# A transformer layer with sparse experts: plain gathers added by VectorE, and another order of the opening

## The edit

The gathers no longer add in memory: each of the 32 writes into the free tiles of `xs`, three groups of eight gathers at a time, and VectorE adds each group to `resid` in two instructions. The last of these adds stands behind the epilogue. TensorE begins with 40 dummy matmuls of ones. The moments and variances of all groups come ahead of VectorE's reading of Q and K of group 0; ScalarE normalises groups 1 to 3 between its parts of the split; Q and K of group 1 are computed in the prologue and V of group 0 later. `rope` has two buffers. SyncE alone writes and loads the parts of the first sequence, which it shared with ScalarE. Routing starts 2 steps, placing 3 steps and scattering one block earlier; splits move; the expert stages begin 2 steps later, gathers one block later. ScalarE reads a step's banks ahead of its copy of PV.

```diff
--- before.py
+++ after.py
@@ -42,43 +42,32 @@
 OUTS = 3
 
 FIRST, LAST = -LEAD, NBLK + 1
-FIRST_SHARED, FIRST_SPARSE = 0, 46
+FIRST_SHARED, FIRST_SPARSE = 0, 48
+WARM = 40
 XRING = 7
 XW = C + 1
-PICKED = 8
+PICKED = 3
 
 SCRATCH_ORDER = ((0, 2), (1, 0), (0, 1), (1, 1), (0, 0), (1, 2))
 SPLIT_STAGES = 5
 PART_STAGES = (1, 3, 4)
 SPLIT_BLOCK = {
-    (1, 0, 0): -3, (1, 1, 0): -2, (1, 0, 1): 2, (1, 1, 1): 2,
-    (2, 0, 0): 5, (2, 1, 0): 5, (2, 0, 1): 10, (2, 1, 1): 10,
-    (3, 0, 0): 14, (3, 1, 0): 15, (3, 0, 1): 17, (3, 1, 1): 18,
+    (1, 0, 0): -4, (1, 1, 0): -4, (1, 0, 1): -3, (1, 1, 1): -3,
+    (2, 0, 0): 6, (2, 1, 0): 6, (2, 0, 1): 10, (2, 1, 1): 10,
+    (3, 0, 0): 13, (3, 1, 0): 14, (3, 0, 1): 16, (3, 1, 1): 17,
 }
-RESIDUAL_BLOCK = {11: 0, 12: 1, 13: 2, 16: 3}
-SCRATCH_BLOCK = {2: -1, 3: 4, 4: 7, 5: 12, 6: 16, 7: 19}
+RESIDUAL_BLOCK = {11: 0, 12: 1, 13: 2, 15: 3}
+SCRATCH_BLOCK = {2: -1, 3: 1, 4: 8, 5: 12, 6: 16, 7: 19}
 ROUTE_STAGES = 12
 PLACE_STAGES = 7
-ROUTE_STEP = -14
-PLACE_STEP = -5
-SORTED_LEAD, STORED_LAG = 5, 12
-SCATTER_BLOCK = -1
+ROUTE_STEP = -16
+PLACE_STEP = -8
+SORTED_LEAD, STORED_LAG = 4, 12
+SCATTER_BLOCK = -2
 SCATTERS = 4
-GATHER_BLOCK = 20
-GATHERS = 4
-BETWEEN = 4
-GATHER_TILES = tuple(range(NT - NTB, NT)) + tuple(range(NT - NTB))
-
-
-def gather_order():
-
-    order = []
-    for n in range(NT + BETWEEN):
-        if n < NT:
-            order.append((n, 0))
-        if n >= BETWEEN:
-            order.append((n - BETWEEN, 1))
-    return order
+GATHER_BLOCK = 21
+ADD_STEPS = (113, 117, 125)
+GATHER_GROUPS = (G - 1,) + tuple(range(G - 1))
 
 
 def sparse_step(j):
@@ -100,9 +89,9 @@
         put("H", g, (step + 3) // 4, (step + 3) % 4)
     for h in range(2 * B):
         put("M", h, (8 * h - 6) // 4, (8 * h - 6) % 4)
-    for g, blk in ((1, 0), (2, 8), (3, 16)):
+    for g, blk in ((0, -3), (1, 0), (2, 8), (3, 16)):
         put("V", g, blk, 3)
-    for g, blk in ((1, -4), (2, 2), (3, 12)):
+    for g, blk in ((2, 2), (3, 12)):
         put("Q0", g, blk, 0)
         put("Q1", g, blk, 2)
         put("K0", g, blk + 1, 0)
@@ -122,7 +111,7 @@
 
 
 PROLOGUE = (("X", 0), ("Q0", 0), ("Q1", 0), ("K0", 0), ("K1", 0), ("X", 1), ("X", 2), ("X", 3), ("GATE", 0),
-            ("V", 0))
+            ("Q0", 1), ("Q1", 1), ("K0", 1), ("K1", 1))
 EPILOGUE = (("T2", B - 1), ("O1", B - 1))
 PLAN = plan()
 
@@ -212,7 +201,7 @@
         xw = sb("xw", [P, G, NTB, XW])
         resid = sb("resid", [P, G, NTB, C])
         xT = sb("xT", [P, G, GT])
-        rope = sb("rope", [P, 2, 2, GT])
+        rope = sb("rope", [P, 2, 2, 2, GT])
         rest = sb("rest", [P, 2, GT])
         parts = sb("parts", [P, 2, PARTS, GT], bf16)
         q_hat = sb("q_hat", [P, 2, H // 2, T], bf16)
@@ -279,8 +268,7 @@
         xs_ld = [sem(f"xs_ld{j}") for j in range(XRING)]
         th_ready, th_scaled, hid_weighed = sem("th_ready"), sem("th_scaled"), sem("hid_weighed")
         ys_done = [sem(f"ys_done{k}") for k in range(OUTS)]
-        first_added = [sem(f"first_added{k}") for k in range(PICKED)]
-        both_added = [sem(f"both_added{g}") for g in range(G)]
+        gathered, picked_added = [sem(f"gathered{k}") for k in range(PICKED)], sem("picked_added")
         out_done = sem("out_done")
         dve_step, pool_step = sem("dve_step"), sem("pool_step")
         block = ctx.enter_context(nc.Block())
@@ -318,9 +306,9 @@
 
 
             cols = slice(slot * T, (slot + 1) * T)
-            whole, left, part = rope[:, w, 0, cols], rest[:, w, cols], [parts[:, w, k, cols] for k in range(PARTS)]
+            whole, left, part = rope[:, g % 2, w, 0, cols], rest[:, w, cols], [parts[:, w, k, cols] for k in range(PARTS)]
             if stage == 0:
-                return engine.tensor_tensor(whole, whole, rope[:, w, 1, cols], ALU.add)
+                return engine.tensor_tensor(whole, whole, rope[:, g % 2, w, 1, cols], ALU.add)
             if stage == 1:
                 if g:
                     queue.wait_ge(scratch_done[slot], 16 * WRITES * g)
@@ -357,11 +345,10 @@
                 if b:
                     sp.wait_ge(parts_done[slot], 2 * PARTS * (g + 1))
                 for at, (w, run) in enumerate(SCRATCH_ORDER):
-                    if b or w == 0:
-                        if not b:
-                            sp.wait_ge(parts_done[0], at + 1)
-                        dram, parted = scratch_run(b, w, run)
-                        sp.dma_start(dram, parted).then_inc(scratch_done[slot], 16)
+                    if not b:
+                        sp.wait_ge(parts_done[0], at + 1)
+                    dram, parted = scratch_run(b, w, run)
+                    sp.dma_start(dram, parted).then_inc(scratch_done[slot], 16)
 
             def load_hats(h):
                 sp.wait_ge(scratch_done[(h // 2) % 2], 16 * WRITES * (h // 4 + 1))
@@ -370,7 +357,7 @@
                 else:
                     sp.wait_ge(s2_ready, 2 * NQ * (h - 3))
                 for r in range(2):
-                    for w in range(1 if h < 2 else 2):
+                    for w in range(2):
                         hat, dram = hat_rows(h, w, r)
                         sp.dma_start(hat, dram).then_inc(hat_ld[h % 4], 16)
 
@@ -419,9 +406,10 @@
                         store_sorted(j)
                 if (4 * blk + i + 5) % 8 == 0 and 0 <= 4 * blk + i + 5 < 16 * B:
                     load_max((4 * blk + i + 5) // 8)
-            for g in range(G - 1):
-                sp.wait_ge(both_added[g], 16 * NTB)
-                sp.dma_start(out[g], resid[:, g]).then_inc(out_done, 16)
+            for at, g in enumerate(GATHER_GROUPS):
+                if g < G - 1:
+                    sp.wait_ge(picked_added, TOPK * (at + 1))
+                    sp.dma_start(out[g], resid[:, g]).then_inc(out_done, 16)
             last = resid[:, G - 1]
             for s in range(GB):
                 emptied(sp, ("O1", GB * (G - 1) + s))
@@ -597,6 +585,9 @@
                 if s == SB - 1:
                     last.then_inc(pv_done, 1)
 
+            pe.wait_ge(consts_ready, 1)
+            for n in range(WARM):
+                nc.tensor.matmul(PV[:, 0:P], ones_sb[:], ones_sb[:], start=True, stop=True)
             for kind, n in PROLOGUE:
                 fill(kind, n)
             for blk, i in steps():
@@ -693,31 +684,19 @@
             nc.scalar.activation(std[:, 0], veps[:, 0], ACT.Sqrt).then_inc(std_ready, 1)
             normalise(0)
             read("X", 0)
+            act.wait_ge(stats_ready, 2)
+            nc.scalar.activation(std[:, 1:], veps[:, 1:], ACT.Sqrt).then_inc(std_ready, 1)
             for w in range(2):
+                normalise(w + 1)
                 act.wait_ge(rope_added, w + 1)
-                nc.scalar.activation(parts[:, w, 0, 0:T], rope[:, w, 0, 0:T], ACT.Copy).then_inc(parts_done[0], 1)
+                nc.scalar.activation(parts[:, w, 0, 0:T], rope[:, 0, w, 0, 0:T], ACT.Copy).then_inc(parts_done[0], 1)
             for w in range(2):
                 act.wait_ge(rest_ready, w + 1)
                 nc.scalar.activation(parts[:, w, 1, 0:T], rest[:, w, 0:T], ACT.Copy).then_inc(parts_done[0], 1)
-            for at, (w, run) in enumerate(SCRATCH_ORDER):
-                if w == 1:
-                    act.wait_ge(parts_done[0], at + 1)
-                    dram, parted = scratch_run(0, w, run)
-                    act.dma_start(dram, parted).then_inc(scratch_done[0], 16)
-            act.wait_ge(stats_ready, 2)
-            nc.scalar.activation(std[:, 1:], veps[:, 1:], ACT.Sqrt).then_inc(std_ready, 1)
-            for g in range(1, G):
-                normalise(g)
+            normalise(3)
             for g in range(1, G):
                 read("X", g)
-            act.wait_ge(scratch_done[0], 16 * WRITES)
-            act.wait_ge(hat_zeroed, 2)
-            for h in range(2):
-                for r in range(2):
-                    hat, dram = hat_rows(h, 1, r)
-                    act.dma_start(hat, dram).then_inc(hat_ld[h], 16)
             read("GATE", 0)
-            read("V", 0)
             act.dma_start(wgu_sb[:], wgu).then_inc(ld_up, 16)
             act.wait_ge(wd_zeroed, 1)
             for z in range(2):
@@ -742,14 +721,14 @@
             for blk, i in steps():
                 if blk == 1 and i == 0:
                     halve_shared()
+                for kind, n in items_before(blk, i):
+                    read(kind, n)
                 if i == 2 and blk >= 1 and blk % QB == 0:
                     b = blk // QB - 1
                     act.wait_ge(pv_done, QB * (b + 1))
                     if b:
                         filled(act, ("T1", b - 1))
                     nc.scalar.activation(pv_sb[:].rearrange("p a t -> p (a t)"), PV[:], ACT.Copy).then_inc(pv_copied, 1)
-                for kind, n in items_before(blk, i):
-                    read(kind, n)
                 if 0 <= blk < NBLK:
                     exponentials(blk * NQ + i)
             for kind, n in EPILOGUE:
@@ -895,10 +874,11 @@
```

(70 more changed lines are left out.)

## What the kernel has to compute

```python
def reference(x, Wqkv, bqkv, Wout, bout, gate_w, gate_b, shared_wg, shared_wu, shared_wd,
              experts_wg, experts_wu, experts_wd):
    xn = layernorm(x)                                   # over the 128 columns, no scale or bias
    q, k, v = split(xn @ Wqkv + bqkv)                   # [B, 16, 256, 8] each
    q, k = q * cos + rotate_half(q) * sin, k * cos + rotate_half(k) * sin
    probs = softmax(einsum('bhtd,bhsd->bhts', q, k) / sqrt(8))
    attn = einsum('bhts,bhsd->bhtd', probs, v)          # heads side by side: [B, 256, 128]
    a = attn @ Wout + bout
    values, chosen = top_k(sigmoid(xn @ gate_w + gate_b), k=2)
    values = values / sum(values)
    mlp = lambda wg, wu, wd: (silu(xn @ wg) * (xn @ wu)) @ wd
    experts = sum over the two chosen e of values[e] * mlp(experts_w*[e])
    return x + a + xn + mlp(shared_w*) + experts
```

## Baseline

| | |
|---|---|
| Time, median of 3 runs | 274.93 us (273.77 to 275.19) |
| The profiled execution's own time | 273.73 us |
| Its span, first to last instruction | 271.9 us |
| Mean granted TensorE clock | 0.859 |
| Busy: PE / DVE / ACT / POOL | 206.1 / 151.6 / 123.6 / 151.0 us |
| Chain that ended last, by engine | POOL 35%, PE 34%, issue 14%, DVE 9% |
| Its largest lines | the gathers (line 1078) 16%, the scatters (line 1054) 12% |

### Its profile

The page is one execution under the profiler, slowest core; times in us unless marked ns, Lnnn a source line. Parts: engine busy times, 40 slices in busy tenths (PEclk is TensorE's granted clock), DMA queues, the critical chain, the costliest instruction groups (busy, mean ns, idle before and its releaser), DMA issues.

```text
span 271.9 us, 4723 instructions
## 1 busy us (share of the span) xinstructions
PE 206.1 (76%) x1603; PEld 128.7 (47%) x1603; DVE 151.6 (56%) x374; ACT 123.6 (45%) x256; POOL 151.0 (56%) x172
## 2 busy tenths in 40 slices
PE   0543997376895999992999999899999999875000
PEld 0211782034652654661466787778774455334000
DVE  5184018989474788771577656465658886201000
ACT  1315610012542477742355676765676775762000
POOL 9763003234788778789206455515004888888881
PEclk9995559565598999998699999999999999998555
DMA  7995849212130182644081547614445533324333
GB/s 236 320 256 173 225 76 287 46 49 82 57 103 8 50 233 72 188 127 118 9 236 49 162 136 199 171 55 124 134 134 132 98 41 40 38 34 77 38 69 96
DMA packets 50913, 32.48 MB, mean 119 GB/s; under 512 B 4542, under 2 KB 48830, under 8 KB 50622
## 3 DMA queue, kind: packets, MB, share of 16 engines
q1 hardware_dynamic: 40522, 20.87, 27.5%
q10 hardware_dynamic: 4736, 7.10, 9.3%
q0 software_dynamic: 5632, 4.21, 8.8%
HBM read 16.21 MB, written 15.77 MB: 118 GB/s over the span
## 4 chain that ended last, share of the span: by engine, by line
POOL 35%; PE 34%; issue 14%; DVE 9%; DMA 3%; ACT 2%; POOLq 1%; SPq 0%; DVEq 0%; ACTq 0%
POOL resid L1078 16%; POOL x_sorted L1054 12%; PE PV L593 5%; PE Fc L474 3%; PE Fb L458 2%; PE S2b L579 2%; DMA x_sb<-in_x 2%; PE Fa L505 2%; DVE mx L973 2%; DVE rope L901 2%; PE S1b L565 2%; PE Fb L521 2%; PE S1a L565 2%; PE S2a L579 2%; POOL rope L323 2%
## 5 line engine op out<-in xcount | busy, mean ns | idle before, releaser
L973 DVE TENSOR_REDUCE mx<-S1a 128x2 f32<-128x512 f32 x64 | 44.1, 689 | 32.8 <-PE S1a L565 32.5
L1078 POOL DMA_INDIRECT resid<-y_sorted,slot_of x32 | 49.4, 1544 | 21.9 <-DMA y_sorted<-ys 12.5
L739 ACT ACTIVATE probs<-S2b 128x512 f32<-128x512 f32 x64 | 38.0, 594 | 28.4 <-PE S2b L579 27.8
L739 ACT ACTIVATE probs<-S2a 128x512 f32<-128x512 f32 x64 | 38.2, 597 | 23.0 <-PE S2a L579 22.8
L973 DVE TENSOR_REDUCE mx<-S1b 128x2 f32<-128x512 f32 x64 | 44.1, 689 | 8.1 <-PE S1b L565 7.1
L593 PE MATMUL PV<-probs,vx 128*32 128x256 f32 x512 | 41.6, 399 | 2.1 <-ACT probs L739 1.5
L1054 POOL DMA_INDIRECT x_sorted<-xw,slot_of x32 | 32.0, 999 | 9.8 <-issue 8.4
L565 PE MATMUL S1a<-k_hat,q_hat 96*128 96x256 bf16 x128 | 26.4, 290 | 11.2 <-DVE mx L973 11.2
L565 PE MATMUL S1b<-k_hat,q_hat 96*128 96x256 bf16 x128 | 26.3, 289 | 5.4 <-DVE mx L973 5.3
L1062 POOL TENSOR_TENSOR hid<-hid,xs 128x256 f32<-128x256 f32 x12 | 7.5, 622 | 39.3 <-DVE hid L911 39.3
L323 POOL TENSOR_TENSOR rope<-rope 128x256 f32<-128x256 f32 x14 | 10.6, 755 | 31.6 <-DVE rope L901 31.5
(11 more groups left out here) (208 smaller groups left out, 357.9 us busy)
## 6 DMA issues: line engine op xcount, KB each, us to landing
x_sorted<-ys ACTq DMA_DIRECT2D x1, 3096.0 KB, 16.4
xs<-x_sorted SPq DMA_DIRECT2D x12, 258.0 KB, 3.1
q_hat<-q_parts SPq DMA_DIRECT2D x32, 96.0 KB, 2.4
y_sorted<-ys SPq DMA_DIRECT2D x12, 256.0 KB, 2.4
k_hat<-k_parts SPq DMA_DIRECT2D x28, 96.0 KB, 2.6
q_parts<-parts SPq DMA_DIRECT2D x8, 192.0 KB
k_parts<-parts SPq DMA_DIRECT2D x7, 192.0 KB
wgu_sb<-in_wgu ACTq DMA_DIRECT2D x1, 1088.0 KB, 5.7
```

The costliest lines, as they stand in the source:

```text
L739: nc.scalar.activation(probs[:, head % (2 * NQ), :], S2[head % 2][:], ACT.Exp, scale=SCALE).then_inc(exp_done, 1)
L973: nc.vector.tensor_reduce(mx[:, (q // QB) % 2, (q // 2) % 2, :, q % 2, i], S1[i % 2][:].rearrange("p (t s) -> p t s", t=SB), axis=AX.X, op ...
L1078: nc.gpsimd.indirect_dma_start(resid[:, g, at, :], None, ys_dram, bass.IndirectOffsetOnAxis(ap=slot_of[:, t, k:k + 1], axis=0), compute_op ...
```

## On the chip

Run time went down by 10.3%.

| | before | after |
|---|---|---|
| Time, median (10 runs each) | 274.71 us (273.68 to 275.29) | 246.21 us (244.50 to 247.47) |
| Ratio | | 0.8971, 95% interval 0.8946 to 0.8997 |
| Span of the profiled execution | 271.9 us | 246.7 us |
| Last attention result added, VectorE | 252.2 us | 241.8 us |
| First and last gather start, GpSimd | 207.5 and 264.8 us | 199.0 and 238.6 us |

The kernel became 28.5 us faster. The profiled execution after (248.7 us) is somewhat longer than the timed ones, so its positions in time are up to 2.5 us late against the median.

What follows compares the result with a forecast made beforehand. Bound by GpSimd's 32 gathers at the end and a serial chain in the opening: 274.9 - 18 + 2.5 + 1.5 - 13 gives about 248 us, the attention chain 247; predicted 247 us, range 239 to 256.

Steps and rivals of the forecast that it cites:

- The gathers were worth 18 us to GpSimd: End of kernel, GpSimd: 32 plain gathers at the plain scatter's cost take 41 us instead of 59, 18 us off the path.
- Two chains end almost level: End of kernel: with gathers ending earlier, GpSimd and attention finish nearly together; beyond about 15 us only a shorter opening pays.
- 6 us behind that addition: End of kernel, attention chain: last adds and store take 6 us after the last attention result is added.
- The two adds: End of kernel, VectorE: of eight adds of about 0.7 us, only the last two are on the path, costing 1.5 us.
- The 2.5 us for expert stages that begin two steps later: Expert stages: beginning two steps later costs about 2.5 us.
- The reordered opening gives 13 us: Opening: work moved into idle time, earlier scores and scatters and less GpSimd lateness save 13 us in all, an estimate.
- Scores should have started 5 us earlier: Opening: moving moments, normalisation and group 1's rope, V leaving the prologue and perhaps a higher clock start scores some 5 us earlier.
- VectorE should have had 5 us less work before the slots are known: Opening, VectorE: 5 us less work before the slots are known.
- Scatters should have started 8 to 10 us earlier: Opening to middle, GpSimd: scatters start 8 to 10 us earlier, removing most of its lateness.
- GpSimd's lateness held up the middle: From 100 to 130 us: TensorE is idle 6 us, mostly while VectorE waits for GpSimd's late residual.
- The dummies may lift the clock: Opening, TensorE: dummy matmuls may raise the granted clock, 0.50 from 30 to 40 us; no separate size given.
- The strongest way to slower: A plain gather still costs GpSimd 1.84 us and the opening gains nothing: 279 us; slower was given 0.02.

## Afterwards

### Why the prediction was right

**The main cause.** Of the 28.5 us, 14.4 come from the plain gathers alone: with only them changed the kernel took 260.1 us instead of 274.4. The reordered opening alone gave 11.1 us (263.4 us). The last 3 us appear only together, since each part alone leaves the other chain at the end: on top of the new opening the gathers gave 17.2 us (263.4 to 246.2), on top of the gathers the opening gave 13.9 (260.1 to 246.2).

**The gathers were worth 18 us to GpSimd: right.** The forecast gave a plain gather the price of the plain scatter, 1.0 us and 0.30 between. It measured 0.94 us at the median, 1.25 us from start to start, and the 32 took 40.6 us (199.0 to 239.5) against the 41 forecast and the 59 of before. The new gathers also write to another tile and follow another order; no run parts these from the missing addition.

**Two chains end almost level: right.** The last gather ends at 239.5 us and the last attention result is added from 241.8. That is why the last two adds and the stores follow the attention chain. The forecast put 6 us behind that addition; it was 4.9 (241.8 to 246.7). The two adds took 1.4 us, forecast 1.5. The 2.5 us for expert stages that begin two steps later was measured by no run of its own; with the old gathers in the new kernel the first gather came 10.4 us earlier than before and the last attention result 12.7, a difference of 2.3 us that fits.

**The reordered opening gives 13 us: right in sum, wrong in its parts.** It gave 13.9 us on top of the plain gathers. The attention chain ended 10.4 us earlier in the profiled execution (252.2 to 241.8), 12.7 in the one with the old gathers (239.5), and 14.2 in the one without dummies (238.0). The forecast reasoned in three steps.

- Scores should have started 5 us earlier. The first score matmul came at 38.2 us instead of 39.1, and at 35.9 in the execution without dummies: 1 to 3 us earlier. TensorE's gate matmuls took 7.0 us again, at a granted 0.50 before and after. What had changed is that Q and K of group 1 were now computed ahead of the scores.
- VectorE should have had 5 us less work before the slots are known. From 40 us to the first scatter it was busy 17.4 us instead of 22.4, so this was right; but it stood idle 3.5 us of that stretch instead of 2.1, 3.0 of them waiting for TensorE's scores.
- Scatters should have started 8 to 10 us earlier. They started 3.6 us earlier (64.5 to 60.9), 6.0 without dummies. This step failed, and the first one, on which it rests, with it.

The term that was missing is the order within GpSimd's own work. Between its first scatter and the first residual it had 32 scatters and six split batches before, and four batches after; two moved ahead, where it was idle. With those two alone put back the kernel took 254.3 us, 8 us more, the only piece of the opening that a run priced by itself, next to the dummies. The other 5.8 us (260.1 with the plain gathers alone, to 254.3) are divided by no run. The two errors cancelled, which was luck: 3.6 us of earlier start and 6.3 us of moved batches (3.17 us each) make 9.9 us, near the 8 to 10 us forecast for the start alone, and the first residual did start 10.4 us earlier. Of the timeline before, and then of that after:

```profile
125.67 1.18 POOL L1028 TENSOR_TENSOR resid<-x_sb,xw 128x512 f32<-128x512 f32 x1
```

```profile
115.29 1.18 POOL L1024 TENSOR_TENSOR resid<-x_sb,xw 128x512 f32<-128x512 f32 x1
```

**GpSimd's lateness held up the middle: right, but it travels two ways.** VectorE's wait for the residual fell from 6.9 to 1.3 us. Of the waits before, between 65 and 135 us:

```profile
DVE resid L931 <- POOL resid L1031: 6.9, 1, 6.9
```

TensorE now also stands 3.3 us for the maxima, whose transfer waits in SyncE's queue behind one that needs GpSimd's split; with the two batches back it was 9.7 us. With routing, placing and scattering at their old steps the wait was 5.0 us at the residual and none in the queue, and the time the same within noise (245.5 us). There the slots were ready no later (first scatter at 59.8 us against 60.9), and the split that the queue needs stood ahead of the last four scatters. From its first scatter to its first residual GpSimd took 54.4 us there and in the kernel after, and 60.8 with the two batches back. So what stands in that run counts, and not the step number at which it may begin.

**A little came back behind the stall.** From the first attention result of `resid` to the last it took 124.0 us before (128.2 to 252.2) and 121.5 after (120.3 to 241.8). It was 124.3 us with the plain gathers alone and 121.0 to 121.5 in the four other kernels with the new opening, so it belongs to the opening. The mean granted clock from 130 to 170 us was 0.95 before and 1.00 after; 5% of 40 us is 2 us, an estimate that fits, but no run isolated it.

**The dummies may lift the clock: wrong.** Without them the kernel took 246.6 us, with them 246.2. The 40 took 4.45 us, 111 ns each, TensorE then stood idle 3.8 us, and the first matmuls of Q and K followed at 0.85 us each either way, where later ones take 0.43. The Trainium skill, "TensorE: Matmul & The Clock Gate", Part 1, says that the default state is throttled and activity releases the throttle. The traces agree in so far as the dummies ran near that page's pace for the throttled array (107 ns at 128 columns). In the kernel with the new opening and the old gathers the 40 took 4.22 us, and the granted clock in its rows fell from 1.00 to 0.50 at about 8.5 us, while TensorE stood idle from 5.4 to 9.4 us: if the dummies had raised the clock at their very end, it was lost again before the first real matmul.

**The strongest way to slower, a plain gather at 1.84 us, was refuted** by the 1.25 us above.

### What to carry to other kernels

A gather that adds in memory can cost the issuing engine much more than a plain one (here 1.54 us against 0.94); when that engine ends the program, move the addition to an engine that is idle by then. Before trusting the gain, look for the chain that ends next: here it allowed 14.4 of 18 us until it was shortened too. And read an in-order queue as part of the path: work that an engine can do while idle belongs ahead of its long serial run, and a small transfer that a busy engine needs must not stand behind one that waits for a late engine.

### What the runs showed of the hardware

The accumulating indirect transfer of 128 rows of 512 bytes kept GpSimd 1.54 us, the plain one 0.94, and the software queue carried 5632 packets before and 2048 after, for the same 4.21 MB. After, that is 32 packets for each of 64 transfers; if the 32 scatters had as many before, each adding gather had 144, an estimate from these two rows. The page of the kernel before, and then that of the kernel after:

```profile
q0 software_dynamic: 5632, 4.21, 8.8%
```

```profile
q0 software_dynamic: 2048, 4.21, 5.8%
```

In the kernel after, the granted clock in the rows read 1.00 for the first 20 us, while the float32 matmuls of 512 columns went at 0.85 us from 11.9 to 17.1 us and at 0.43 us where they ran fast. With the new opening and the old gathers the same column read 0.50 from 10 to 15 us, and the second matmul pair of Q and K took 1.81 us there against 1.91. So in the first 20 us the durations tell the pace, and that column does not in every execution. TensorE's pace also rose at different moments in different executions of the same prologue: the second pair of Q and K of group 1 took 1.91 us in the kernel after and 1.50 in the one without dummies, and 1.49 in the one that has the dummies and the two split batches back. That makes up 1.6 of the 2.3 us by which the first score matmul moved (35.9 to 38.2 us), and the times of the kernel after spread over 3.0 us (244.5 to 247.5).
